# Order of TensorE's work in the expert rounds of a two-layer transformer kernel

## The chip, the cores and the metric

The kernel runs on one Trainium2 chip, as one program on 8 cores. The metric is the device time of the slowest core, in microseconds (us). Each core computes 256 tokens of the second layer's output; the cores don't exchange data.

## The reference, cut to what matters

Two layers, each an attention and a feed-forward part with modulation by a small vector. Only the feed-forward part of the second layer is touched by the change, and the last steps of the attention ahead of it. That part runs R = 4 rounds over E = 4 experts, each with a hidden width of 512:

```python
cur = x
for r in range(R):
    flat = cur.reshape(-1, h)
    logits = flat @ Wg[r] + bg[r]
    vals, idx = jax.lax.top_k(logits, TOPK)
    w = jax.nn.softmax(vals, axis=-1)
    cw = jnp.sum(jax.nn.one_hot(idx, E, dtype=flat.dtype) * w[..., None], axis=1)
    hmid = jax.nn.gelu(jnp.einsum('nh,ehf->enf', flat, W1) + b1[:, None, :])
    y = jnp.einsum('enf,efh->enh', hmid, W2) + b2[:, None, :]
    out = jnp.einsum('ne,enh->nh', cw, y)
    cur = cur + out.reshape(b, s, h)
```

All experts are computed for all tokens, and `cw` weighs them. A round needs the finished `cur` of the round before.

## The kernel before

The tokens of a core stand as 256 columns (`OWN`), the 128 channels as partitions. Five instruction streams are written out by hand, one per engine, and joined by semaphores (`wait_ge`, `then_inc`); each engine works its own list in order. No planner has a hand in the stretch that the change touches.

**A product in three parts.** For precision an operand is split into a high and a low part. A product of an expert is three matmuls into one bank: high weights by high input, low weights by high input, high weights by low input (lines 1108, 1109, 1112 in `product`). The input of a round is `CUR` with its high part `CTH` and its low part `CTL`; the hidden values have the high part `HMH` and the low part `HML`.

**A round on TensorE** (from line 1151). `up(x, e)` makes the four chunks of 128 hidden rows of expert e in banks 2 to 5: 12 matmuls. Each chunk waits until the gelus of the expert before have read its bank (`g_gelu`). Only the very first chunk of a round waits for `CTL` (`g_ctl`). `down(x, e)` sums the four chunks of the hidden values into bank 6 or 7: 12 matmuls, each chunk behind its low part (`g_low`), the last one raising `g_y`. `logits` are 4 small products; `spread_choice` are 16 products that copy the weights `CW` to all partitions, behind `g_cw`. The order in a round is up 0, logits, up 1, down 0, up 2, spreading, down 1, up 3, down 2, down 3.

**ScalarE** (`gelu`, line 1353 on) runs gelu twice per chunk from PSUM: L1360 into `HMF` (plain) and L1363 into `HMH` (high part). `HMF` has four places and waits for the low part of four chunks ago. `HMH` and `HML` have eight places, so an expert overwrites the one two before it, and ScalarE waits for the end of that expert's `down` first. Between the experts come one tanh (L1367) and two copies of the spread weights into `CWB` (L1374).

**VectorE** takes `HML` as the difference of `HMF` and `HMH` (`low`, L1725), works out the choice of experts (`choose`, `chosen`, L1698 to L1718), and weighs and adds an expert's output (`weigh`, L1733 and L1737, L1740, L1741). L1740 writes the next `CTH`, L1741 the next `CUR`, L1745 `CTL`. Its order in a round is low 0, choose, low 1, chosen, low 2, weigh 0, weigh 1, low 3, weigh 2, weigh 3.

**Ahead of the first round** TensorE has three short groups, each behind a step of VectorE: L1095, L1100, and the turning of the normalised tokens, L1104. VectorE then makes `CUR` (L1687), copies it to `CTH` (L1689) and subtracts (L1691).

**Zero products.** `idle_products` (L807) multiplies a tile of zeros into a bank that nobody reads at the time, 512 columns in bf16. It is called in two places of the first layer's stretch: 56 products behind the projections and 12 in the attention.

The wait that ScalarE has ahead of `HMH`, untouched by the change:

```python
                    if f == 0 and n >= 2:
                        act.wait_ge(s["g_y"], n - 1)
```

Of the kernel before, what the change touches and what calls it, by code (L numbers as in the profile page):

```python
# [15 lines left out]
P = 128  # L16
# [7 lines left out]
OWN = MINE * T  # L24
# [4 lines left out]
E1, F1, R1 = 4, 512, 4  # L29
# [375 lines left out]
def build(nc, io, out):  # L405
    ctx = ExitStack()
    with ctx:
# [103 lines left out]
        HMF = over.enter_context(nc.sbuf_tensor("HMF", [P, FC, OWN], F32))  # L511
# [289 lines left out]
        def _(pe):  # L801
# [291 lines left out]

            pe.wait_ge(s["dc_ready1"], 1)
# [6 lines left out]
            last.then_inc(s["o_psum1"], 1)  # L1101
            pe.wait_ge(s["g_normal"], 1)
# [4 lines left out]
            def product(o, wh, wl, xh, xl, start, stop, low_ready=None):  # L1107
                mm(o, wh, xh, start=start, stop=False)  # L1108
                mm(o, wl, xh, start=False, stop=False)  # L1109
                if low_ready:  # L1110
                    pe.wait_ge(*low_ready)
                return mm(o, wh, xl, start=False, stop=stop)  # L1112

            def up(x, e):
                for f in range(FC):
                    k = FC * (E1 * x + e) + f
                    if k >= FC:
                        pe.wait_ge(s["g_gelu"], k - FC + 1)
                    product(PS[:, 2 + f, 0:OWN], W1H[:, e, P * f:P * f + P], W1L[:, e, P * f:P * f + P], CTH[:, :], CTL[:, :],
                            True, True, (s["g_ctl"], x + 1) if e == 0 and f == 0 else None).then_inc(s["g_up"], 1)  # L1120

            def down(x, e):
# [3 lines left out]
                for f in range(FC):  # L1126
                    k = FC * n + f
                    pe.wait_ge(s["g_low"], k + 1)
                    last = product(PS[:, 6 + e % 2, 0:OWN], W2H[:, e, f, :], W2L[:, e, f, :], HMH[:, k % (2 * FC), :], HML[:, k % (2 * FC), :],
                                   f == 0, f == FC - 1)  # L1130
# [21 lines left out]
            for x in range(R1):  # L1152
                pe.wait_ge(s["g_cth"], x + 1)
# [5 lines left out]
                spread_choice(x)  # L1159
                down(x, 1)  # L1160
                up(x, 3)
# [8 lines left out]
        def _(act):  # L1170
# [182 lines left out]
            def gelu(x, e):  # L1353
                n = E1 * x + e
                for f in range(FC):
                    k = FC * n + f
                    act.wait_ge(s["g_up"], k + 1)
                    if k >= FC:
                        act.wait_ge(s["g_low"], k - FC + 1)
                    A(HMF[:, f, :], PS[:, 2 + f, 0:OWN], ACT.Gelu_apprx_tanh, bias=B1[:, e, f:f + 1])  # L1360
# [24 lines left out]
        def _(dve):  # L1385
# [300 lines left out]
            dve.wait_ge(s["g_turn"], 1)  # L1686
            V.tensor_scalar(CUR[:, :], PS[:, 7, 0:OWN], MODC[:, 1, 3:4], MODC[:, 1, 2:3], ALU.mult, ALU.add).then_inc(s["g_cur"], 1)  # L1687
            dve.wait_ge(s["g_cur"], 1)
            V.tensor_copy(CTH[:, :], CUR[:, :]).then_inc(s["g_cth"], 1)  # L1689
            dve.wait_ge(s["g_cth"], 1)  # L1690
# [323 lines left out]
```

## Time and profile before

| | us |
|---|---|
| median of 3 timed runs | 478.42 (476.29 to 478.70) |
| the profiled execution | 479.75 |
| its span on the slowest core (6) | 478.0 |
| spans of all cores | 468.3 to 478.0 |
| TensorE matmul busy, share | 387.2, 81% |
| VectorE busy, share | 314.7, 66% |
| ScalarE busy, share | 213.1, 45% |
| GpSimd busy, share | 101.3, 21% |

The profile is one execution, read on the slowest core. Times in its rows count from the start of that core's span. A matmul row gives the start, the modelled duration (several are in flight at once, so starts tell the pace), line, tiles and shape; in square brackets stands how long the engine had been idle and what ended that. The granted clock of TensorE is a share of 2.4 GHz: 1.00, or 0.50 for 1.2 GHz. The four rounds lie between 401 and 474 us on core 6.

### The profile page before, as it was taken

The page shows a single profiled execution, that of the slowest core. Times are in us where ns is not written, and L with a number is a line of the kernel's source. Part 1 is how long each engine was busy: PE and PEld are TensorE (multiplying, and loading weights), DVE is VectorE, ACT ScalarE, POOL GpSimd, SP SyncE. Part 2 cuts the span into 40 slices and gives each one's busy share as a digit, 9 for nine tenths or more (in the row PEclk, how much of TensorE's full clock was granted, in tenths as well). Part 3 has the DMA queues.
Part 4 walks back from the last instruction along what each step waited for, and adds up shares of the span by engine and source line. Part 5 has one row for each costly group of instructions (what it writes and reads, how often), then busy time and mean ns, then how long its engine had stood idle before and what let it go on. Part 6 is the DMA issues. An engine that isn't in the chain of part 4 may idle for free.

```text
span 478.0 us, 7253 instructions; the slowest of 8 cores (468.3 to 478.0 us)
## 1 busy us (share of the span) xinstructions
PE 387.2 (81%) x2506; PEld 210.5 (44%) x2506; DVE 314.7 (66%) x836; ACT 213.1 (45%) x410; POOL 101.3 (21%) x185
## 2 busy tenths in 40 slices
PE   1897896999999999998777897527888756988976
PEld 1442232233232347537345873201233115988965
DVE  4563762999898895784689548317788104766775
ACT  1240052556765853741223011120476762875864
POOL 4263148200003030320440043020222320000000
PEclk9997775999999999999889889565599785988899
DMA  7848400000000000003000110045002000000000
GB/s 194 175 111 142 110 3 1 9 7 12 6 8 1 8 2 1 8 2 53 0 1 0 33 36 4 1 73 102 29 5 85 10 6 1 1 1 1 2 1 11
DMA packets 13112, 15.01 MB, mean 31 GB/s; under 512 B 3027, under 2 KB 11987, under 8 KB 12564
## 3 DMA queue, kind: packets, MB, share of 16 engines
q1 hardware_dynamic: 12308, 13.87, 13.1%
q10 hardware_dynamic: 768, 0.68, 0.8%
q8 instruction: 20, 0.33, 0.3%
q14 instruction: 16, 0.13, 0.1%
HBM read 6.61 MB, written 0.13 MB: 14 GB/s over the span
## 4 chain that ended last, share of the span: by engine, by line
PE 51%; DVE 20%; issue 10%; ACT 6%; DMA 5%; POOL 5%; SPq 3%; POOLq 0%; ACTq 0%; DVEq 0%
PE PS L981 8%; PE PS L1044 7%; PE PS L908 6%; DVE NMA L1499 4%; PE PS L1037 3%; PE PS L950 3%; DVE X L1638 2%; PE PS L955 2%; PE PS L1112 2%; PE PS L1108 2%; DMA X<-x 2%; SPq L690 2%; PE PS L1109 2%; DVE NMB L1499 2%; PE PS L1147 2%
## 5 line engine op out<-in xcount | busy, mean ns | idle before, releaser
L1221 ACT ACTIVATE PB<-PS 128x1024 f32<-128x1024 f32 (+3 forms) x128 | 107.0, 866 | 56.0 <-PE PS L955 31.9
L908 PE MATMUL PS<-KT,QT 64*128 64x512 bf16 (+3 forms) x256 | 75.8, 386 | 21.6 <-DMA QT<-QP 10.5
L1496 DVE CUSTOM_DVE_ANT_0 CSV<-PS,CAUSAL 128x128 f32<-128x128 f32 (+3 forms) x128 | 56.1, 486 | 31.7 <-PE PS L908 31.0
L1499 DVE TENSOR_REDUCE NMA<-PS 128x1 f32<-128x512 f32 x96 | 60.0, 683 | 18.9 <-PE PS L908 18.8
L981 PE MATMUL PS<-PB,VA 128*32 128x256 f32 (+3 forms) x640 | 64.3, 477 | 2.0 <-ACT OT L1249 1.2
L908 PEld LDWEIGHTS PS<-KT,QT 64*128 64x128 bf16 x256 | 19.3, 95 | 84.9 <-issue 22.8
L1360 ACT ACTIVATE HMF<-PS,COLS 128x256 f32<-128x256 f32 x64 | 31.5, 492 | 28.3 <-PE PS L1112 28.2
L950 PE MATMUL PS<-QT,KT 64*128 64x512 bf16 (+3 forms) x192 | 38.8, 341 | 0.2
L1725 DVE TENSOR_TENSOR HML<-HMF,HMH 128x256 fp32r<-128x256 f32 x64 | 26.1, 424 | 18.9 <-ACT HMH L1363 18.7
L1044 PE MATMUL PS<-PROD,PK 128*128 128x128 f32 x256 | 31.9, 288 | 2.3 <-DVE PROD L1588 2.2
L1044 PEld LDWEIGHTS PS<-PROD,PK 128*128 128x128 f32 x256 | 31.1, 203 | 5.5 <-issue 5.5
L1363 ACT ACTIVATE HMH<-PS,COLS 128x256 fp32r<-128x256 f32 x64 | 31.7, 496 | 0.0
L1231 ACT ACTIVATE NMT<-PS 48x128 bf16<-48x128 bf16 (+1 forms) x12 | 3.2, 268 | 57.5 <-PE PS L915 57.3
L1108 PE MATMUL PS<-CTH,W1H 128*128 128x256 f32 x64 | 21.9, 342 | 4.9 <-DVE CTH L1740 3.6
L1499 DVE TENSOR_REDUCE NMB<-PS 128x1 f32<-128x512 f32 x32 | 20.0, 683 | 4.3 <-PE PS L908 4.3
L1112 PE MATMUL PS<-CTL,W1H 128*128 128x256 f32 x64 | 21.0, 329 | 1.1 <-DVE CTL L1745 1.1
L981 PEld LDWEIGHTS PS<-PB,VA 128*32 128x32 f32 x640 | 13.0, 110 | 20.2 <-issue 10.1
L1638 DVE SCALAR_TENSOR_TENSOR X<-PS,GW,X 128x128 f32<-128x128 f32 x64 | 17.6, 344 | 5.2 <-PE PS L1066 5.0
L1109 PE MATMUL PS<-CTH,W1L 128*128 128x256 f32 x64 | 20.6, 322 | 0.0
L1588 DVE TENSOR_TENSOR PROD<-SCR,QF 128x2048 f32<-128x2048 f32 x8 | 18.3, 2284 | 1.8 <-ACT SCR L1302 1.7
L1108 PE MATMUL PS<-HMH,W2H 128*128 128x256 f32 x64 | 19.1, 298 | 0.0
L955 PE MATMUL PS<-LATER,IDB 128*128 128x128 bf16 x128 | 19.0, 233 | 0.0
(247 smaller groups left out, 681.3 us busy)
## 6 DMA issues: line engine op xcount, KB each, us to landing
KT<-KP SPq DMA_DIRECT2D x40, 64.0 KB
CSV<-w SPq DMA_DIRECT2D x2, 1024.0 KB, 6.8
QT<-QP SPq DMA_DIRECT2D x22, 64.0 KB
PK<-small SPq DMA_DIRECT2D x1, 1125.5 KB, 22.1
CSV<-rope SPq DMA_DIRECT2D x1, 1024.0 KB, 16.2
PK<-first SPq DMA_DIRECT2D x1, 640.0 KB, 7.4
X<-x SPq DMA_DIRECT2D x2, 256.0 KB, 8.1
KT<-FILL SPq DMA_DIRECT2D x4, 128.0 KB, 11.5
```

What stands on the lines that cost most here:

```text
L908: mm(PS[:, b, 0:wide], queries, KT[r:r + 64, c, 2 * q + r2, 0:wide], start=True, stop=True).then_inc(s[f"mx_full{l}"], 1)
L950: last = mm(PS[:, at + a, q0:HALF], KT[r:r + 64, j // GT, 2 * q + r2, P * (j % GT):P * (j % GT) + P], QT[r:r + 64, h, 2 * q + r2, q0:HALF] ...
L981: last = mm(PS[out_rows:out_rows + 32, 6, q0:w], VA[:, v0:v0 + 32], moving, start=first, stop=g == len(gs) - 1)
L1044: last = mm(PS[:, b, 0:P], IDF, PROD[:, 2 + i, P * g:P * g + P], start=g == 0, stop=g == H - 1)
L1108: mm(o, wh, xh, start=start, stop=False)
L1109: mm(o, wl, xh, start=False, stop=False)
L1112: return mm(o, wh, xl, start=False, stop=stop)
L1221: A(PB[:, n % 6, :, q0:512], PS[:, at:at + 2, q0:512], ACT.Exp, scale=scale).then_inc(s[f"exp_done{l}"], 1)
L1360: A(HMF[:, f, :], PS[:, 2 + f, 0:OWN], ACT.Gelu_apprx_tanh, bias=B1[:, e, f:f + 1])
L1363: A(HMH[:, k % (2 * FC), :], PS[:, 2 + f, 0:OWN], ACT.Gelu_apprx_tanh, bias=B1[:, e, f:f + 1]).then_inc(s["g_gelu"], 1)
L1496: V.tensor_tensor_reduce(spill, PS[:, b, 0:wide], CAUSAL[:, 512 - wide:512], 1.0, LOWEST, ALU.add, ALU.max, dst)\
L1499: V.tensor_reduce(dst, PS[:, b, 0:wide], AX.X, ALU.max).then_inc(s[f"vector_read{l}"], 1)
```

## The change

- Order of a round on TensorE: `up(x, 3)` moves ahead of `down(x, 1)`.
- Order within `up(x, 0)`: first the two high products of all four chunks, then, behind `g_ctl`, the four low ones. In the other experts the products keep their order.
- Waits in `down`: the two high products of a chunk wait for `g_gelu` only, the low one for `g_low`.
- `HMF` gets eight places instead of four, and its wait reaches back eight chunks.
- `CTH` of the first round is written straight from PSUM instead of copied from `CUR`.
- Zero products: 14 behind the second attention, 10 behind L1100's group, and 4 ahead of each round's `up(x, 0)`.

```diff
+            idle_products(0, 14)
             pe.wait_ge(s["dc_ready1"], 1)
...
             last.then_inc(s["o_psum1"], 1)
+            idle_products(0, 10)
             pe.wait_ge(s["g_normal"], 1)
...
-            def product(o, wh, wl, xh, xl, start, stop, low_ready=None):
+            def product(o, wh, wl, xh, xl, start, stop, low_ready):
                 mm(o, wh, xh, start=start, stop=False)
                 mm(o, wl, xh, start=False, stop=False)
-                if low_ready:
-                    pe.wait_ge(*low_ready)
+                pe.wait_ge(*low_ready)
                 return mm(o, wh, xl, start=False, stop=stop)

+            def high_chunk(e, f):
+                o = PS[:, 2 + f, 0:OWN]
+                mm(o, W1H[:, e, P * f:P * f + P], CTH[:, :], start=True, stop=False)
+                mm(o, W1L[:, e, P * f:P * f + P], CTH[:, :], start=False, stop=False)
+
+            def low_chunk(e, f):
+                mm(PS[:, 2 + f, 0:OWN], W1H[:, e, P * f:P * f + P], CTL[:, :], start=False, stop=True).then_inc(s["g_up"], 1)
+
             def up(x, e):
+                n = E1 * x + e
+                if e == 0:
+                    if n:
+                        pe.wait_ge(s["g_gelu"], FC * n)
+                    for f in range(FC):
+                        high_chunk(e, f)
+                    pe.wait_ge(s["g_ctl"], x + 1)
+                    for f in range(FC):
+                        low_chunk(e, f)
+                    return
                 for f in range(FC):
-                    k = FC * (E1 * x + e) + f
-                    if k >= FC:
-                        pe.wait_ge(s["g_gelu"], k - FC + 1)
-                    product(...)
+                    pe.wait_ge(s["g_gelu"], FC * (n - 1) + f + 1)
+                    high_chunk(e, f)
+                    low_chunk(e, f)
...
                     k = FC * n + f
-                    pe.wait_ge(s["g_low"], k + 1)
+                    pe.wait_ge(s["g_gelu"], k + 1)
                     last = product(PS[:, 6 + e % 2, 0:OWN], W2H[:, e, f, :], W2L[:, e, f, :], HMH[:, k % (2 * FC), :], HML[:, k % (2 * FC), :],
-                                   f == 0, f == FC - 1)
+                                   f == 0, f == FC - 1, (s["g_low"], k + 1))
...
             for x in range(R1):
+                idle_products(2, 4)
                 pe.wait_ge(s["g_cth"], x + 1)
                 up(x, 0)
...
                 spread_choice(x)
+                up(x, 3)
                 down(x, 1)
-                up(x, 3)
                 down(x, 2)
...
-                    if k >= FC:
-                        act.wait_ge(s["g_low"], k - FC + 1)
-                    A(HMF[:, f, :], PS[:, 2 + f, 0:OWN], ACT.Gelu_apprx_tanh, bias=B1[:, e, f:f + 1])
+                    if k >= 2 * FC:
+                        act.wait_ge(s["g_low"], k - 2 * FC + 1)
+                    A(HMF[:, k % (2 * FC), :], PS[:, 2 + f, 0:OWN], ACT.Gelu_apprx_tanh, bias=B1[:, e, f:f + 1])
...
+            V.tensor_scalar(CTH[:, :], PS[:, 7, 0:OWN], MODC[:, 1, 3:4], MODC[:, 1, 2:3], ALU.mult, ALU.add).then_inc(s["g_cth"], 1)
             V.tensor_scalar(CUR[:, :], PS[:, 7, 0:OWN], MODC[:, 1, 3:4], MODC[:, 1, 2:3], ALU.mult, ALU.add).then_inc(s["g_cur"], 1)
+            dve.wait_ge(s["g_cth"], 1)
             dve.wait_ge(s["g_cur"], 1)
-            V.tensor_copy(CTH[:, :], CUR[:, :]).then_inc(s["g_cth"], 1)
-            dve.wait_ge(s["g_cth"], 1)
```

## Rows read from the trace of the kernel before

**Rows 1.** Spans and mean granted clock of the cores.

```profile
core 6: 478.0 us, clock 0.876
core 7: 474.2 us, clock 0.883
```

**Rows 2.** Waits of core 6, 400 to 478 us: who for whom, total us, times, longest.

```profile
ACT HMF L1360 <- PE PS L1112: 28.2, 12, 11.4
```

**Rows 3.** ScalarE on core 6: start, duration, instruction, [idle before, releaser].

```profile
402.54 0.48 ACT L1360 ACTIVATE HMF<-PS,COLS 128x256 f32<-128x256 f32 x1 [11.43 <-PE PS L1112]
...
457.81 0.47 ACT L1360 ACTIVATE HMF<-PS,COLS 128x256 f32<-128x256 f32 x1 [3.64 <-PE PS L1112]
...
463.53 0.32 ACT L1367 ACTIVATE TH<-TH 128x8 f32<-128x8 f32 x1
...
466.68 1.13 ACT L1374 ACTIVATE CWB<-PS 128x512 f32<-128x512 f32 x2
468.95 0.48 ACT L1360 ACTIVATE HMF<-PS,COLS 128x256 f32<-128x256 f32 x1 [1.13 <-PE PS L1112]
469.32 0.47 ACT L1363 ACTIVATE HMH<-PS,COLS 128x256 fp32r<-128x256 f32 x1
```

**Rows 4.** TensorE on core 6, fourth round and end, same columns.

```profile
456.52 0.39 PE L1108 MATMUL PS<-CTH,W1H 128*128 128x256 f32 x1 [1.22 <-DVE CTH L1740]
...
457.39 0.39 PE L1112 MATMUL PS<-CTL,W1H 128*128 128x256 f32 x1 [0.36 <-DVE CTL L1745]
...
465.07 2.05 PE L1147 MATMUL PS<-PK,CW 128*128 128x128 f32 x16 [0.64 <-DVE CW L1718]
466.88 0.36 PE L1108 MATMUL PS<-HMH,W2H 128*128 128x256 f32 x1
...
468.27 0.28 PE L1112 MATMUL PS<-HML,W2H 128*128 128x256 f32 x1
...
468.63 0.28 PE L1112 MATMUL PS<-CTL,W1H 128*128 128x256 f32 x1
...
474.32 0.44 PE L1166 MATMUL PS<-PK,CUR 128*128 128x128 f32 x2 [1.22 <-DVE CUR L1741]
```

**Rows 5.** VectorE on core 6, same columns.

```profile
401.07 0.29 DVE L1689 CAST CTH<-CUR 128x256 fp32r<-128x256 f32 x1
...
472.01 0.43 DVE L1725 TENSOR_TENSOR HML<-HMF,HMH 128x256 fp32r<-128x256 f32 x1 [0.30 <-ACT HMH L1363]
472.35 0.48 DVE L1733 SCALAR_TENSOR_TENSOR YS<-PS,COLS,CWB 128x256 f32<-128x256 f32 x1
...
473.84 0.42 DVE L1741 TENSOR_TENSOR CUR<-CUR,YS 128x256 f32<-128x256 f32 x1
```

**Rows 6.** TensorE on core 6 ahead of the first round, same columns.

```profile
393.85 1.22 PE L1095 MATMUL PS<-DCM,PK 64*128 64x256 f32 x2 [4.49 <-DVE DCM L1677]
395.58 1.22 PE L1100 MATMUL PS<-WOG,oT 128*128 128x128 f32 x4 [0.51 <-DVE oT L1680]
399.77 0.69 PE L1104 MATMUL PS<-PK,XN 128*128 128x128 f32 x2 [2.96 <-DVE XN L1418]
```

**Rows 7.** Stretches of core 6: length, busy us per engine, granted clock, DMA share, GB/s.

```profile
385.00:389.00 4.00, 3.21 (x50) 0.99 (x48) 0.00 (x0) 3.67 (x5) 1.17 (x1) 1.00 0.00 0
...
391.00:401.00 10.00, 3.13 (x8) 1.72 (x8) 3.82 (x12) 0.11 (x1) 0.72 (x1) 0.50 0.01 4
...
438.00:445.00 7.00, 6.70 (x31) 6.71 (x32) 4.23 (x18) 5.70 (x16) 0.00 (x0) 0.52 0.01 4
```

**Rows 8.** Zero products in TensorE's timeline, first core 6, then core 7.

```profile
27.63 12.25 PE L807 MATMUL PS<-STILL 128*128 128x512 bf16 x56
...
46.90 5.30 PE L807 MATMUL PS<-STILL 128*128 128x512 bf16 x12
```

**Rows 9.** The instruction that ends rounds 1 to 3, core 0, then core 6.

```profile
L1740 DVE TENSOR_TENSOR CTH<-CUR,YS x3: 425/425/425, 410.7 to 446.4; 128x256 fp32r<-128x256 f32 x3
...
L1740 DVE TENSOR_TENSOR CTH<-CUR,YS x3: 425/426/426, 419.1 to 456.0; 128x256 fp32r<-128x256 f32 x3
```

More of the change, by code:

```diff
@@ L510, in build @@
         HMH, HML = (over.enter_context(nc.sbuf_tensor(n, [P, 2 * FC, OWN], F32R)) for n in ("HMH", "HML"))
-        HMF = over.enter_context(nc.sbuf_tensor("HMF", [P, FC, OWN], F32))
+        HMF = over.enter_context(nc.sbuf_tensor("HMF", [P, 2 * FC, OWN], F32))
         CTH, CTL = (over.enter_context(nc.sbuf_tensor(n, [P, OWN], F32R)) for n in ("CTH", "CTL"))
@@ L1105, in _ @@
             last.then_inc(s["g_turn"], 1)
-            def product(o, wh, wl, xh, xl, start, stop, low_ready=None):
+            def product(o, wh, wl, xh, xl, start, stop, low_ready):
                 mm(o, wh, xh, start=start, stop=False)
                 mm(o, wl, xh, start=False, stop=False)
-                if low_ready:
-                    pe.wait_ge(*low_ready)
+                pe.wait_ge(*low_ready)
                 return mm(o, wh, xl, start=False, stop=stop)
-            def up(x, e):
-                for f in range(FC):
-                    k = FC * (E1 * x + e) + f
-                    if k >= FC:
-                        pe.wait_ge(s["g_gelu"], k - FC + 1)
-                    product(PS[:, 2 + f, 0:OWN], W1H[:, e, P * f:P * f + P], W1L[:, e, P * f:P * f + P], CTH[:, :], CTL[:, :],
-                            True, True, (s["g_ctl"], x + 1) if e == 0 and f == 0 else None).then_inc(s["g_up"], 1)
+            def high_chunk(e, f):
[4 more added lines that the diff above has]
+                mm(PS[:, 2 + f, 0:OWN], W1H[:, e, P * f:P * f + P], CTL[:, :], start=False, stop=True).then_inc(s["g_up"], 1)
+            def up(x, e):
+                n = E1 * x + e
[8 more added lines that the diff above has]
+                    return
+                for f in range(FC):
+                    pe.wait_ge(s["g_gelu"], FC * (n - 1) + f + 1)
+                    high_chunk(e, f)
+                    low_chunk(e, f)
             def down(x, e):
@@ L1724, in low @@
                     dve.wait_ge(s["g_gelu"], k + 1)
-                    V.tensor_tensor(HML[:, at, :], HMF[:, f, :], HMH[:, at, :].bitcast(F32), ALU.subtract).then_inc(s["g_low"], 1)
+                    V.tensor_tensor(HML[:, at, :], HMF[:, at, :], HMH[:, at, :].bitcast(F32), ALU.subtract).then_inc(s["g_low"], 1)
             def weigh(x, e):
```

## The prediction

> **What bounds the kernel now.** I looked first at the cores, because the time is that of the slowest: core 6 has 478.0 us, the next longest shown 474.2 [rows 1]. The profiled execution took 479.75 us for that span, so 1.75 us lie around it; the three timed runs have a median of 478.42 us, 1.33 us less. The change touches only what follows the last attention product, the last 90 us, so I read that stretch on core 6.
>
> The waits of that stretch say who waits: ScalarE stood 28.2 us for up-products (11.4 us of it once, ahead of the first round) [rows 2]. But idle time isn't a bound by itself, so I followed round four, the least disturbed, step by step. Its chain is:
> - TensorE starts the up-products when `CTH` is there, at 456.52; the third product waits for `CTL` and starts at 457.39; the first gelu starts at 457.81 [rows 3, 4].
> - ScalarE then works through experts 0 and 1 without a break to the tanh at 463.53: two gelus per chunk, 16 instructions, 0.357 us each. This part is bound by ScalarE [rows 3].
> - The tanh feeds `CW`, for which TensorE waits 0.64 us; the 16 spreading products run from 465.07 to the next product at 466.88 [rows 4].
> - Then come 12 down-products of expert 1 (466.88 to 468.27 by their starts) and three up-products of expert 3, whose last is issued at 468.63 and releases the gelu at 468.95. ScalarE had finished the two `CWB` copies at 467.81 and stood 1.13 us. This part is bound by TensorE [rows 3, 4].
> - The eight gelus of expert 3 end just ahead of the last low part, which VectorE begins at 472.01. Behind it VectorE alone counts: two weighings, last `CUR` at 473.84 [rows 5].
>
> On a core with a quiet clock a round takes 17.85 us (core 0: 410.7 to 446.4 is two rounds); on core 6 the same two rounds took 36.9, 1.2 more [rows 9]. In the second of them TensorE ran at a granted clock of 0.52 for seven microseconds, so mostly at 1.2 GHz [rows 7].
>
> **Part 1, the order: expert 3's up ahead of expert 1's down.** It looks like a gain, since 1.13 us of ScalarE's idle time end in `up(3)`. Follow both instructions of the first chunk. After the spreading products, 12 up-products run from 466.88 to 468.27, the places that `down(1)` had. Their banks are free: the last gelu of expert 2 is over before the `CWB` copies end. The third is done by about 467.5, so the gelu into `HMF` starts when the copies end, at 467.8 instead of 468.95. But L1362 is unchanged: the gelu into `HMH` waits for `g_y` at n - 1. For expert 3 that is the end of `down(1)`, because `HMH` and `HML` have eight places and expert 3 overwrites expert 1's. `down(1)` now follows all 12 up-products: products 13 to 24 are issued at 0.12 us each, the last at 468.27 + 12 x 0.12 = 469.71. With the latency of row 468.63 to 468.95 (0.32 us) ScalarE goes on at 470.03. Before, that instruction started at 469.32 [rows 3, 4]. So one 1.13 us wait is traded for one of about 1.9 us an instruction later, and the round ends **0.71 us later**. Check: before, 15 products and one gelu stood between spreading and `HMH`; now it is 24 products. Nine more products are 1.08 us, less 0.36 for the gelu, is 0.72.
>
> What is late next? Low parts, `down(2)`, `down(3)` and weighing keep their distance from the last gelu. VectorE's `weigh(1)` also comes later, and `low(3)` is queued behind it. Two weighings and one adding take 472.35 to 473.84, so one of each about 1.0 [rows 5]: VectorE is free at 471.0, ahead of the second chunk's gelu end at 471.2, so only the first low part is late and nothing waits for it. The doubled `HMF` frees a wait on `g_low`, but ScalarE's idle time here is put down to TensorE, 28.2 us [rows 2]: nothing. At 1.2 GHz a product takes 0.22 (31 in 6.7 us [rows 7]), and the nine extra ones cost 9 x 0.22 - 0.36 = 1.6.
>
> **Part 2, high products first at the seam.** Before: two high products, the wait for `CTL`, one low product; the first gelu 1.29 us after TensorE's start. Now: eight high products from 456.52. Twelve products after a pause took 1.39 us from first to last start (466.88 to 468.27), 0.20 for the first step and then 0.12 each, so the eighth is issued at 457.44 and the first low one at 457.56, against 457.39: +0.17, less the 0.11 by which a product just after a wait takes longer (0.39 against 0.28), **+0.1 us** [rows 4]. The three other chunks come 0.6 us earlier, which ScalarE can't use.
>
> **Part 3, finer waits in `down`.** The two high products of a chunk no longer wait for its low part. Only the last chunk could profit. There the third product must wait for the low part anyway, and the last weighing waits for VectorE's own queue (about 1.0 us of the previous weighing and adding) longer than for TensorE's three products. The 64 added waits are nearly all fulfilled when reached, and the pace of 0.12 us holds across such waits now. Nothing.
>
> **Part 4, zeros at the seams between rounds.** Four zero products of 512 columns: 12.25/56 = 0.22 us each at 2.4 GHz, 5.30/12 = 0.44 at 1.2 GHz [rows 8]. Queued behind the last down-product, 0.9 us lie in the 1.2 us in which TensorE waits for `CTH`. Free at 2.4 GHz; at 1.2 GHz 1.76 us, some 0.5 late, and the eight high products lie behind. What they can bring is the long half-clock stretch: up to -1.2 us on a core that had one, nothing on a quiet core.
>
> **Part 5, zeros ahead of the first round, and `CTH` straight from PSUM.** Now TensorE idles from 389.4 to 393.85 and the granted clock is 0.50 from 391 to 401 [rows 6, 7]. With 14 zeros (3.1 us) and 10 zeros (2.2 us) in gaps of 4.5 and 3.0 us, three groups could run at 2.4 GHz. The pair of 128-column turns costs 0.69 us slow (L1104) and 0.44 fast (L1166): -0.25 [rows 4, 6]. The groups L1095 and L1100, 1.22 us each with twice the columns, I take at -0.5 each, an estimate from that pair. `CTH` no longer waits for the copy (0.29 and its start): -0.3 [rows 5]. The four zeros before `up(0)` end about when `CTH` does at 2.4 GHz: 0. First gelu after `CTH`: before 402.54 - 401.36 = 1.18 (no wait for `CTL` there), now 1.4: +0.2 [rows 3, 5]. Sum **-1.3 us** if the clock is held.
> If it falls as it does now (from about 390.8): six zeros run fast and eight at 0.44, L1095 starts 0.5 late; the 10 zeros then take 4.4 us and push L1104 another 1.3; the last four push the start of `up(0)` by 1.0; less 0.3 for `CTH`; nine products instead of three at 0.22 each before the first gelu, +1.3. That is +3.9, less what a returning clock spares. I take **+2.5**. Which value? On the record the clock stayed at 1.00 through the early 56 zeros, and on another core 12 zeros ran entirely at the low level [rows 8]. The start now is like the first, with full clock when the zeros begin [rows 7]; I take the clock held on most cores.
> The Trainium skill, TensorE: Matmul & The Clock Gate, part 1 (the HAM clock gate), says that the throttled level is the default, and that activity releases it. By that alone the clock is held throughout and the -1.3 and -1.2 come in full, which is the base of the second rival. The trace agrees with the direction: the clock fell in the idle time after 389.4 [rows 6, 7].
>
> **The sum.** Order: 4 x 0.7 = 2.8. Highs first: 3 x 0.1 = 0.3. Start: -1.3. On a quiet core +1.8. On core 6 also -1.2 for the long stretch, and about -0.4 for its slow first round (18.2 us instead of 17.85): +0.2. Core 7 would go from 474.2 to 476.0 and stay below core 6. So this execution would go from 479.75 to 479.95. A median run is shorter and has less clock loss to win back; between +0.2 and +1.8 I take +1.0 on 478.42: **479.4 us**. With 1.2 us for the scatter of the timed runs beside +0.2 and +1.8, this case alone spans 477.4 to 481.4.
>
> **Rivals.**
> 1. *The zeros become the wait* (slower). Mechanism of part 5: at 1.2 GHz 24 zeros stand in TensorE's order ahead of real products. It decides where the clock falls before L1095; below that the 14 zeros are hidden. Since the slowest of eight cores counts, one core is enough. Start +2.5, rounds +3.1, less 1.6 on a core like 6: +4, 482.4 us. For it: the low-level zeros of core 7 [rows 8]. Against it: full clock as they begin. Chance 0.25.
> 2. *The clock is the gain, the order costs nothing* (faster). If my wait on `g_y` is hidden (say TensorE issues `down(1)` early enough), the rest is -1.3 - 1.6 + 0.3 = -2.6: 475.8 us. Against it: the sum of 24 products. Chance 0.12.
> 3. *The half clock meets the 24 products.* With part 1's chain a stretch at 1.2 GHz behind the spreading costs 24 x (0.22 - 0.12) = 2.4 us a round; one or two rounds on the slowest core: 481.8 to 484.2 us. Now such stretches lie behind the seams, where ScalarE covers half of them. Chance 0.08.
> 4. *The change does nothing measurable where it aims*: high-first and finer waits are in my sum at +0.3 and 0 already. It is part of the forecast.
>
> **How the numbers follow.** Forecast 0.55. A measurement here tells about 0.5%, 2.4 us, from no change: 476.0 to 480.8. Forecast 0.02 / 0.48 / 0.05 (faster, same, slower); rival 1: 0 / 0.05 / 0.20; rival 2: 0.07 / 0.05 / 0; rival 3: 0 / 0.03 / 0.05. Sums 0.09, 0.61, 0.30. The range 476.2 to 482.6 leaves out rival 2's end and rival 3's.
>
> **What would show it.** Part 1: ScalarE's wait moves from `HMF` (0.7 to 1.1 us per round) to `HMH` of expert 3, 1.7 to 2 us, once per round, ended by the last product of `down(1)`; quiet rounds of 18.6 instead of 17.85 us. Part 2: the first gelu 1.4 us behind TensorE's start. Part 3: unchanged 1.83 us from the start of the last low part to that of the last `CUR`. Part 4: fewer stretches at 0.50 behind the seams. Part 5: L1095's group near 0.7 us and no product of the start released by zeros. The forecast is wrong if rounds stay at 17.85, or if the turns start late behind zeros.

## The result and the profile after

The changed kernel takes 480.19 us (median of 16 runs) against 479.01 us for the kernel before in 16 runs: ratio 1.0043, interval 1.0025 to 1.0062, so +2.1 us with 1.2 to 3.0. That is slower, but by about half a per cent; the medians by themselves differ by 1.2 us. In some executions of either kernel the cores of one die ran at a lower clock and took up to 508 us: ratios, intervals and mean spans leave these out here and below, the medians do not. The forecast was 479.4 us on a base of 478.42, that is +1.0 us. The profiled execution took 479.27 us; the spans of its cores lie between 473.7 and 477.5 us.

The spans of the cores, after:

```profile
core 2: 477.5 us, clock 0.890
...
core 7: 477.5 us, clock 0.902
```

They answer to [rows 1]. No core stands out any more as core 6 did, and none is as early as the 468.3 us of before. Averaged over the eight cores and the runs the span was 475.5 us after; before it was 473.0 to 474.0 in four series. The slowest core lies 3.0 us above that mean now, 3.3 to 4.2 before.

The waits of core 2, 385 to 478 us (who for whom, total us, times, longest), which answer to [rows 2]:

```profile
ACT HMF L1378 <- PE PS L1121: 21.3, 4, 10.1
...
ACT HMH L1381 <- PE PS L1113: 7.6, 4, 1.9
DVE YS L1751 <- PE PS L1113: 7.1, 4, 1.8
...
PE PS L1117 <- DVE CTH L1758: 1.7, 3, 0.6
```

ScalarE's wait for the up-products happens 4 times, no longer 12 as on core 6 before (8 on core 3 before), and a new one of 1.9 us has come in each round: `HMH`, ended by L1113, the down-products. TensorE's own wait for `CTH` is 0.6 us a seam, since zeros fill the rest. Now round four step by step, ScalarE on core 2 first, which answers to [rows 3]:

```profile
456.62 0.47 ACT L1378 ACTIVATE HMF<-PS,COLS 128x256 f32<-128x256 f32 x1 [3.71 <-PE PS L1121]
...
462.35 0.34 ACT L1385 ACTIVATE TH<-TH 128x8 f32<-128x8 f32 x1
...
466.47 0.47 ACT L1378 ACTIVATE HMF<-PS,COLS 128x256 f32<-128x256 f32 x1
...
468.84 0.48 ACT L1381 ACTIVATE HMH<-PS,COLS 128x256 fp32r<-128x256 f32 x1 [1.90 <-PE PS L1113]
```

And TensorE on core 2, against [rows 4]:

```profile
455.25 0.38 PE L1117 MATMUL PS<-CTH,W1H 128*128 128x256 f32 x1 [0.57 <-DVE CTH L1758]
...
463.89 2.05 PE L1164 MATMUL PS<-PK,CW 128*128 128x128 f32 x16 [0.63 <-DVE CW L1736]
465.69 0.36 PE L1117 MATMUL PS<-CTH,W1H 128*128 128x256 f32 x1
...
468.52 0.28 PE L1113 MATMUL PS<-HML,W2H 128*128 128x256 f32 x1
```

The gelu into `HMF` of expert 3 starts without a wait at 466.47. The next instruction, into `HMH`, waits 1.90 us, until `down(1)` has issued its last product at 468.52. From the first product behind the spreading to that gelu it is 468.84 - 465.69 = 3.15 us; the prediction had 470.03 - 466.88 = 3.15. From TensorE's start of the round to the first gelu it is 1.37 us (before 1.29; predicted 1.4). Counted from the tanh, the gelu into `HMF` comes 4.12 us behind it (before 463.53 to 468.95, 5.42), and the one into `HMH` 6.49 (before 463.53 to 469.32, 5.79): the first is 1.3 us earlier, the second 0.7 later.

VectorE at the end of the last round, against [rows 5]:

```profile
471.54 0.43 DVE L1743 TENSOR_TENSOR HML<-HMF,HMH 128x256 fp32r<-128x256 f32 x1 [0.30 <-ACT HMH L1381]
...
473.37 0.42 DVE L1759 TENSOR_TENSOR CUR<-CUR,YS 128x256 f32<-128x256 f32 x1
```

1.83 us from one start to the other, as before. TensorE ahead of the first round, core 2, against [rows 6]:

```profile
388.88 3.20 PE L807 MATMUL PS<-STILL 128*128 128x512 bf16 x14
...
393.43 0.70 PE L1096 MATMUL PS<-DCM,PK 64*128 64x256 f32 x2 [1.36 <-DVE DCM L1695]
394.64 0.71 PE L1101 MATMUL PS<-WOG,oT 128*128 128x128 f32 x4 [0.51 <-DVE oT L1698]
395.19 2.32 PE L807 MATMUL PS<-STILL 128*128 128x512 bf16 x10
398.32 0.44 PE L1106 MATMUL PS<-PK,XN 128*128 128x128 f32 x2 [0.81 <-DVE XN L1436]
```

The two groups took 1.22 us each before and take 0.70 and 0.71 now, the turning 0.44 instead of 0.69, and none of the three is held by zeros. The stretch from there to the end, on the same core (columns as in [rows 7]):

```profile
388.00:473.00 85.00, 75.00 (x520) 62.13 (x520) 53.61 (x167) 53.87 (x143) 1.41 (x2) 1.00 0.01 1
```

That is a granted clock of 1.00 for 85 us. On two of the eight cores it dipped once, behind the group L1101. This is core 1, a stretch first and then TensorE's timeline:

```profile
391.00:395.00 4.00, 4.00 (x14) 1.59 (x13) 1.93 (x8) 0.00 (x0) 0.72 (x1) 0.57 0.00 0
```

```profile
389.31 0.70 PE L1096 MATMUL PS<-DCM,PK 64*128 64x256 f32 x2 [1.34 <-DVE DCM L1695]
...
391.06 4.01 PE L807 MATMUL PS<-STILL 128*128 128x512 bf16 x10
394.91 0.38 PE L1106 MATMUL PS<-PK,XN 128*128 128x128 f32 x2
```

There ten zeros take 4.01 us instead of 2.32, and the turning starts behind them without having waited for VectorE.

**The measure used below.** Arrival at the stretch differs from core to core and from run to run: `DCM` starts between 388.8 and 393.0 us here. So I split what follows on every core into the start (from VectorE's `DCM` instruction to the first gelu) and the rounds (from there to the start of the last `CUR` instruction). A quiet round is one from `CTH` start to `CTH` start at full clock. Each row of the table is one profiled execution; the last two columns set the mean of its eight cores against before (79.2 us) and, where a kernel ran several times, the mean of all cores' spans in all its runs against the runs of before on the same chip (for after, against all four series of before).

| kernel | start | quiet round | start + rounds, mean | against before | mean span against before |
|---|---|---|---|---|---|
| before | 9.15 | 17.81 | 79.2 | | |
| after | 7.84, two cores 8.49 | 18.60 | 80.6 | +1.4 | +1.5 to +2.5 |
| e1_swap_only | 9.15 | 18.51 | 82.8 | +3.6 | +2.4 |
| e2_swap_undone | 7.84 to 8.49 | 17.89 | 77.9 | -1.3 | -1.5 |
| e11_coarse_waits | 7.84 to 8.51 | 18.60 | 80.8 | +1.6 | |
| e3_no_zeros | 10.10 | 18.60 | 83.6 | +4.4 | +4.8 |
| e9_no_zeros_old_highs | 9.32 | 18.52 | 83.3 | +4.1 | |
| e7_start_zeros_only | 7.87 to 8.53 | 18.60 | 82.1 | +2.9 | |
| e8_seam_zeros_only | 10.74, two cores 10.1 and 10.2 | 18.60 | 83.1 | +3.9 | |
| e6_twelve_places | 7.84 to 8.49 | 17.95 | 78.2 | -1.0 | |
| e4_chunk_early | 7.84 to 8.49 | 17.18 | 74.9 | -4.3 | -4.0 |
| e5_early_old_highs | 7.84 to 8.49 | 17.08 | 74.7 | -4.5 | -3.6 |
| e10_eighteen_zeros | 7.84 | 17.10 | 74.5 | -4.7 | -4.4 |
| e12_copied_cth | 7.64, two cores 8.2 and 8.3 | 17.09 | 75.0 | -4.2 | -4.1 |

### The profile page after: what moved, and what is told of

It reads as the page before. It is cut to its first block, busy times and chain, and to the rows that moved or that the text cites. A ratio compares the mean times of both kernels' runs of the same rounds, so it can differ in the third digit from the quotient of the medians.

```text
span 477.5 us, 7329 instructions; the slowest of 8 cores (473.7 to 477.5 us)
## 1 busy us (share of the span) xinstructions
PE 396.7 (83%) x2546; PEld 210.3 (44%) x2546; DVE 313.1 (66%) x836; ACT 212.4 (44%) x410; POOL 101.3 (21%) x185
## 4 chain that ended last, share of the span: by engine, by line
PE 49%; DVE 22%; issue 10%; ACT 7%; POOL 4%; DMA 4%; SPq 3%; ACTq 0%; POOLq 0%; DVEq 0%
PE PS L981 8%; PE PS L908 7%; PE PS L1044 7%; DVE NMA L1517 4%; PE PS L1037 4%; PE PS L950 3%; PE PS L955 3%; SPq L690 3%; ACT HMH L1381 2%; DVE X L1656 2%; DVE NMB L1517 2%; PE PS L1164 2%; DVE HML L1743 1%; ACT HMF L1378 1%; DMA KT<-KP 1%
## 5 line engine op out<-in xcount | busy, mean ns | idle before, releaser
L908 PEld LDWEIGHTS PS<-KT,QT 64*128 64x128 bf16 x256 | 19.5, 95 | 85.8 <-issue 23.4
L1378 ACT ACTIVATE HMF<-PS,COLS 128x256 f32<-128x256 f32 x64 | 34.6, 540 | 21.3 <-PE PS L1121 21.3
L1381 ACT ACTIVATE HMH<-PS,COLS 128x256 fp32r<-128x256 f32 x64 | 35.0, 547 | 7.6 <-PE PS L1113 7.6
L807 PE MATMUL PS<-STILL 128*128 128x512 bf16 x108 | 27.2, 407 | 0.0
L1117 PE MATMUL PS<-CTH,W1H 128*128 128x256 f32 x64 | 20.1, 323 | 3.9 <-DVE CTH L1758 1.7
L1113 PE MATMUL PS<-HML,W2H 128*128 128x256 f32 x64 | 19.3, 302 | 0.0
L1037 PE MATMUL PS<-PROD,PK 128*128 128x256 f32 x64 | 17.3, 432 | 1.7 <-DVE PROD L1577 1.7
## 6 DMA issues: line engine op xcount, KB each, us to landing
PK<-small SPq DMA_DIRECT2D x1, 1125.5 KB, 17.9
```

What stands on the lines that cost most here:

```text
L908: mm(PS[:, b, 0:wide], queries, KT[r:r + 64, c, 2 * q + r2, 0:wide], start=True, stop=True).then_inc(s[f"mx_full{l}"], 1)
L1037: last = mm(PS[:, b, 0:256], IDF, PROD[:, 0, 256 * d:256 * d + 256], start=d == 0, stop=d == HD - 1)
L1378: A(HMF[:, k % (2 * FC), :], PS[:, 2 + f, 0:OWN], ACT.Gelu_apprx_tanh, bias=B1[:, e, f:f + 1])
L1381: A(HMH[:, k % (2 * FC), :], PS[:, 2 + f, 0:OWN], ACT.Gelu_apprx_tanh, bias=B1[:, e, f:f + 1]).then_inc(s["g_gelu"], 1)
```

## The experiments

The expectations name two theories in their own words. What they had to settle: whether the order costs 0.7 us a round, and by which wait; what the zeros give; and whether the order can be had without its price.

### The order alone, on the kernel before, and taken back in the kernel after

```diff
                 spread_choice(x)
-                down(x, 1)
                 up(x, 3)
+                down(x, 1)
```

> The kernel before with nothing changed but the order: expert 3's up-products ahead of expert 1's down-products. Theory A (expert 3's gelu into HMH waits for the end of down(1), which now has 24 products ahead of it instead of 15 and a gelu): quiet rounds 18.5 us instead of 17.82, ScalarE's wait ahead of HMH about 1.9 us once per round, the whole about 2.8 us longer than before, with the half-clock stretches of before. Theory B (the longer round comes from the new things at the seam, eight high products and zeros in TensorE's order, or from the added waits): rounds stay at 17.8 us, no change in time.

481.75 us against 479.53, ratio 1.0045 (1.0015 to 1.0075). Quiet rounds take 18.51 us. The waits of ScalarE on core 1, from 390 us on:

```profile
ACT HMF L1360 <- PE PS L1112: 25.1, 8, 11.4
ACT HMH L1363 <- PE PS L1112: 6.2, 4, 1.8
```

The wait on `HMH` is there with nothing but the order changed. The other way round:

```diff
                 spread_choice(x)
-                up(x, 3)
                 down(x, 1)
+                up(x, 3)
```

> The changed kernel with the old order (down(1), then up(3)); zeros, high products first, finer waits and eight places of HMF stay. Theory A: rounds 17.9 us (18.61 less 0.71), clock held through the rounds, the time about 2.8 us under the changed kernel and 0.7 us under before: ratio to before 0.998. Theory B: rounds stay near 18.6 us, ratio to before 1.004.

477.65 us, ratio 0.9967 (0.9938 to 0.9996). ScalarE on core 2 shows 8 waits on `HMF`, as core 3 of before does, and none on `HMH`; under it the `CTH` instruction that ends rounds 1 to 3:

```profile
ACT HMF L1378 <- PE PS L1121: 26.8, 8, 10.8
```

```profile
L1758 DVE TENSOR_TENSOR CTH<-CUR,YS x3: 424/425/425, 418.4 to 454.2; 128x256 fp32r<-128x256 f32 x3
```

Two rounds in 35.8 us, so 17.9 each, against 18.6 with the new order. Both directions give 0.70 to 0.71 us a round. Everything else in the change together is worth a gain (1.5 us on the mean core); the order eats more than it.

### The finer waits and eight places of HMF, taken back

```diff
             def product(o, wh, wl, xh, xl, start, stop, low_ready):
+                pe.wait_ge(*low_ready)
                 mm(o, wh, xh, start=start, stop=False)
                 mm(o, wl, xh, start=False, stop=False)
-                pe.wait_ge(*low_ready)
...
                     k = FC * n + f
-                    pe.wait_ge(s["g_gelu"], k + 1)
...
-                    if k >= 2 * FC:
-                        act.wait_ge(s["g_low"], k - 2 * FC + 1)
-                    A(HMF[:, k % (2 * FC), :], PS[:, 2 + f, 0:OWN], ACT.Gelu_apprx_tanh, bias=B1[:, e, f:f + 1])
+                    if k >= FC:
+                        act.wait_ge(s["g_low"], k - FC + 1)
+                    A(HMF[:, f, :], PS[:, 2 + f, 0:OWN], ACT.Gelu_apprx_tanh, bias=B1[:, e, f:f + 1])
```

> The changed kernel with the coarse waits again: each chunk of a down waits for its low part before its first high product, and HMF has four places. If neither the finer waits nor the eight places matter, rounds stay at 18.6 us and the last weighing starts 1.0 us behind the one before it, as now. If the finer waits are worth what the two high products take, rounds are up to 0.3 us longer.

Rounds of 18.59 to 18.60 us on every core, the same as with them (18.60 to 18.62). In this one execution they are worth nothing.

### The zeros: all of them, each place, and the high products with them

```diff
-            idle_products(0, 14)
             pe.wait_ge(s["dc_ready1"], 1)
...
-            idle_products(0, 10)
             pe.wait_ge(s["g_normal"], 1)
...
             for x in range(R1):
-                idle_products(2, 4)
                 pe.wait_ge(s["g_cth"], x + 1)
```

> The changed kernel without any of the three kinds of zeros in the second layer (14, 10, and 4 per round). If zeros pay for themselves (theory A): from the start of the DCM step to the first gelu about 9.0 us instead of 7.8, half-clock stretches behind the seams again on about half the core-rounds, a round with a long one 1 to 1.5 us longer, and the whole about 1.5 to 2.5 us over the changed kernel: ratio to before 1.008. If the zeros do nothing or cost (theory B): the same or shorter than the changed kernel, ratio 1.004 or less, quiet rounds shorter than 18.6.

483.58 us, ratio 1.0100 (1.0060 to 1.0141). The start took 10.10 us on all cores, where 9.0 was expected, more than the 9.15 of before. Half-clock stretches are back: 11 of the 24 rounds 2 to 4 took 19.0 to 19.6 us. Core 0, TensorE at the seam behind round one, then the stretches on both sides of it:

```profile
418.77 0.39 PE L1115 MATMUL PS<-CTH,W1H 128*128 128x256 f32 x1 [1.45 <-DVE CTH L1755]
419.23 0.41 PE L1116 MATMUL PS<-CTH,W1L 128*128 128x256 f32 x1
...
420.30 1.05 PE L1119 MATMUL PS<-CTL,W1H 128*128 128x256 f32 x4
```

```profile
415.00:418.00 3.00, 2.32 (x14) 1.63 (x12) 2.46 (x7) 1.43 (x4) 0.00 (x0) 1.00 0.00 0
419.00:423.00 4.00, 4.00 (x22) 3.95 (x21) 1.32 (x4) 2.25 (x7) 0.00 (x0) 0.57 0.00 0
```

TensorE had stood 1.45 us, and behind that the clock is 0.57. The first low product starts 1.53 us after the first high one; at full clock that is about 1.05 (on core 2 of after 455.25 to 456.30). That round took 19.21 us. To part the zeros from the order of the products, the same kernel with the old order of high and low products:

```diff
                     for f in range(FC):
                         high_chunk(e, f)
-                    pe.wait_ge(s["g_ctl"], x + 1)
-                    for f in range(FC):
+                        if f == 0:
+                            pe.wait_ge(s["g_ctl"], x + 1)
                         low_chunk(e, f)
```

> The changed kernel without the second layer's zeros and with the high products in the old order (two high, the wait for CTL, one low, chunk by chunk); the order of up(3) and down(1) is that of the change. It prices high products first at the low clock, against the kernel that only lacks the zeros. If eight high products at 0.21 us each are what cost there: DCM to the first gelu 8.85 us instead of 10.10, rounds 18.53 us with a quiet clock, and a half-clock stretch of three microseconds behind a seam costs nothing again instead of 0.6 (long ones about 1.1 to 1.3, as in the swap-only run). If the high products first are neutral: 10.1 us and 19.2 us as without zeros.

The start took 9.32 us, not 8.85. So highs first cost 10.10 - 9.32 = 0.78 us at the start when the clock is low, and `CTH` straight from PSUM, the only other change of the start that is left, brought nothing: 9.32 is 0.17 *more* than before. Core 3, VectorE and then TensorE:

```profile
398.00 0.55 DVE L1702 TENSOR_SCALAR CTH<-PS,MODC 128x256 fp32r<-128x256 f32 x1 [0.79 <-PE PS L1104]
...
399.10 0.43 DVE L1706 TENSOR_TENSOR CTL<-CUR,CTH 128x256 fp32r<-128x256 f32 x1
```

```profile
399.58 0.58 PE L1119 MATMUL PS<-CTL,W1H 128*128 128x256 f32 x1
```

The high products start earlier, but the first low one cannot start ahead of `CTL`, and `CTL` waits for both `CTH` and `CUR`, which are now two passes over PSUM of about 0.55 us instead of one and a copy of 0.29 [rows 5]. In the rounds the two kernels don't differ clearly (73.5 us against 74.0 from first gelu to end, mean of the cores, one execution each). But their half-clock stretches do. In e3_no_zeros 12 of the 24 seams had one, none longer than 3.4 us; in e9_no_zeros_old_highs 23 had one, and 10 of these were 6.8 us long and cost 0.8 to 1.3 us. What a short one costs depends on the order of the products: one that began 0.5 us behind `CTH` cost 0.2 us with the old order (e9_no_zeros_old_highs, core 0, last round, 18.72 us), one that began 0.6 us behind it 0.85 us with the high products first (e3_no_zeros, core 0, last round, 19.45 us). In the kernel before, the short ones cost nothing. Core 0, whose round with this stretch took 17.81 us:

```profile
431.00:435.00 4.00, 4.00 (x23) 4.00 (x23) 2.72 (x11) 4.00 (x13) 0.00 (x0) 0.57 0.00 0
```

Next, zeros ahead of the first round only:

```diff
             for x in range(R1):
-                idle_products(2, 4)
                 pe.wait_ge(s["g_cth"], x + 1)
```

> The changed kernel with the 14 and 10 zeros of the start, without the four at each seam. From DCM to the first gelu 7.8 us, or 8.5 on cores whose clock dips behind L1101's group; the first round unchanged. Rounds two to four 18.6 us, but with half-clock stretches behind about half the seams and then 19.2 us: with high products first even a short one costs 0.6. If seam zeros do nothing: all rounds 18.6.

Starts of 7.87 and 8.5 us as in the kernel after, but 14 of 24 seams have a half-clock stretch behind them, as many as before. A round with one takes up to 19.57 us. Core 1, the stretch behind its first seam:

```profile
418.00:422.00 4.00, 3.55 (x17) 3.55 (x18) 1.58 (x4) 1.43 (x4) 0.00 (x0) 0.59 0.02 4
```

And zeros at the seams only:

```diff
-            idle_products(0, 14)
             pe.wait_ge(s["dc_ready1"], 1)
...
-            idle_products(0, 10)
             pe.wait_ge(s["g_normal"], 1)
```

> The changed kernel with the four zeros ahead of each round, without the 14 and 10 of the start. The clock is at 0.50 when the first round begins, the four zeros take 1.7 us behind the turns and end about 1 us after CTH: DCM to the first gelu 11.0 us instead of 10.1 without any zeros. Rounds two to four 18.6 us on all cores. If a few zeros never cost: 10.1 us.

The opposite picture: 18.58 to 18.61 us in all 24 rounds, and the start at 10.74 us on six cores, 10.1 and 10.2 on the others. TensorE on core 7:

```profile
398.51 0.69 PE L1104 MATMUL PS<-PK,XN 128*128 128x128 f32 x2 [2.96 <-DVE XN L1434]
398.99 1.91 PE L807 MATMUL PS<-STILL 128*128 128x512 bf16 x4
400.34 0.78 PE L1115 MATMUL PS<-CTH,W1H 128*128 128x256 f32 x1
```

Four zeros at half clock take 1.91 us and hold the first high product, which has no wait of its own: 10.74 - 10.10 = 0.64 us, where 1.0 had been estimated. Zeros ahead of the start and zeros at the seams each do their own part of the work.

### The order without its price

Twelve places for `HMH` and `HML`, so that expert 3 overwrites nothing that `down(1)` reads:

```diff
-        HMH, HML = (over.enter_context(nc.sbuf_tensor(n, [P, 2 * FC, OWN], F32R)) for n in ("HMH", "HML"))
+        HMH, HML = (over.enter_context(nc.sbuf_tensor(n, [P, 3 * FC, OWN], F32R)) for n in ("HMH", "HML"))
...
-                    if f == 0 and n >= 2:
-                        act.wait_ge(s["g_y"], n - 1)
+                    if f == 0 and n >= 3:
+                        act.wait_ge(s["g_y"], n - 2)
```

To make room, `CTH`, `CTL`, `CWB` and `YS` stand at another place in SBUF in this run.

> The changed kernel with twelve places for HMH and HML, so that expert 3 overwrites what two experts back is not needed for: its wait reaches back one down further and is over long before. The order is that of the change. Theory A (the wait on down(1) is what lengthens the round): no wait ahead of HMH; but VectorE has weigh(1), behind down(1), ahead of low(3), which now is late next: lows 469.9 to 471.2 in the times of the changed kernel's round four, rounds 18.0 us. If the wait were no cause: 18.6. If nothing else were late next: 17.5.

475.22 us in one execution. The wait on `HMH` is gone, yet a round takes 17.95 us, only 0.65 less. VectorE on core 1, at the end of round four, with ScalarE's last gelu of that round:

```profile
465.47 0.48 DVE L1753 SCALAR_TENSOR_TENSOR YS<-PS,COLS,CWB 128x256 f32<-128x256 f32 x1 [1.77 <-PE PS L1115]
465.52 0.54 ACT L1383 ACTIVATE HMH<-PS,COLS 128x256 fp32r<-128x256 f32 x1
465.99 0.42 DVE L1757 TENSOR_TENSOR CUR<-CUR,YS 128x256 f32<-128x256 f32 x1
466.45 1.43 DVE L1745 TENSOR_TENSOR HML<-HMF,HMH 128x256 fp32r<-128x256 f32 x4
467.80 0.48 DVE L1753 SCALAR_TENSOR_TENSOR YS<-PS,COLS,CWB 128x256 f32<-128x256 f32 x1
```

This is the next wait in line. ScalarE is no longer held, but VectorE has `weigh(1)` ahead of `low(3)` in its order, and `weigh(1)` stands 1.77 us for `down(1)`. All four low parts of expert 3 then come in one run of 1.43 us, from 466.45 on, when the last gelu is over. That this order costs what is left is read from the rows; no run turned it round.

The other cure gives ScalarE a piece to work on and leaves `down(1)` early: one chunk of `up(3)` ahead of the spreading, where TensorE waits for `CW` anyway, and the rest behind `down(1)`.

```diff
-            def up(x, e):
+            def up(x, e, chunks=range(FC)):
...
-                for f in range(FC):
+                for f in chunks:
...
                 up(x, 2)
+                up(x, 3, range(1))
                 spread_choice(x)
-                up(x, 3)
                 down(x, 1)
+                up(x, 3, range(1, FC))
                 down(x, 2)
```

> The changed kernel with the first chunk of up(3) ahead of the spreading products, in the time in which TensorE waits for CW, then spreading, down(1), and the other three chunks of up(3). Theory A: the gelu into HMH of expert 3 waits only for 12 products behind the spreading and starts 1.4 us earlier in each round; spreading starts 0.1 us late at most; rounds 17.25 us; four rounds 5.5 us under the changed kernel, about 474.7 us, ratio to before 0.992. If the end of the round is bound by something else (VectorE's weighing or TensorE's 45 products behind spreading), rounds between 17.3 and 17.9.

475.96 us, ratio 0.9917 (0.9887 to 0.9946), rounds of 17.16 to 17.20 us (expected 17.25). TensorE on core 6, and ScalarE's wait on `HMH` there:

```profile
458.70 0.39 PE L1117 MATMUL PS<-CTH,W1H 128*128 128x256 f32 x1 [0.21 <-ACT HMH L1382]
459.15 2.02 PE L1164 MATMUL PS<-PK,CW 128*128 128x128 f32 x16
460.93 0.36 PE L1110 MATMUL PS<-HMH,W2H 128*128 128x256 f32 x1
...
462.32 0.28 PE L1113 MATMUL PS<-HML,W2H 128*128 128x256 f32 x1
```

```profile
ACT HMH L1382 <- PE PS L1113: 1.8, 4, 0.5
```

The gelu into `HMF` has its chunk when the `CWB` copies end, and `down(1)` is over 12 products behind the spreading, not 24, so the wait on `HMH` is 0.5 us instead of 1.9. That is 1.42 us a round against after and 0.6 against before. Then the old order of high and low products on top of it (the edit of e9_no_zeros_old_highs):

> The kernel with the first chunk of up(3) ahead of spreading, and the high products in the old order again (two high, the wait for CTL, one low, then chunk by chunk). With the clock held by the zeros, the early eight high products cost 0.08 us per seam (first gelu 1.43 us after CTH in the changed kernel, 1.35 before) and nothing ahead of the first round, where CTL is there in time: rounds 17.09 instead of 17.17 us, the whole 0.3 us less, ratio to before 0.991. If the high products first are worth something at the held clock, rounds get longer than 17.2.

474.76 us against 477.90, ratio 0.9935 (0.9912 to 0.9958). Rounds of 17.08 us: the high products first cost 0.1 us a round at full clock. In this start the dip behind L1101's group was still there on three cores. So 18 zeros instead of 14 ahead of `dc_ready1`:

```diff
-            idle_products(0, 14)
+            idle_products(0, 18)
```

> The best version so far (first chunk of up(3) ahead of spreading, old order of high and low products, all zeros) with 18 instead of 14 zeros behind the second attention. They end about 0.6 us before L1096's operand is there, so TensorE idles 0.5 us instead of 1.35. If the dip of the clock behind L1101's group comes from that idle time, it is gone on all cores and DCM to the first gelu is 7.84 us everywhere instead of 8.5 on three to five cores of eight; rounds 17.09; time 0.3 us less at most, ratio to before 0.991 to 0.993. If the dip comes from the pauses behind (0.5 and 0.8 us), 8.5 us stays on some cores.

474.29 us against 478.47, ratio 0.9897 (0.9865 to 0.9928): **faster than before by 1.0%**, the lowest ratio of all runs, though its interval overlaps those of the other versions with the early chunk. The start is 7.84 us on all eight cores. TensorE on core 4 (the trace kept 17 records of the 18 zeros):

```profile
390.33 3.83 PE L807 MATMUL PS<-STILL 128*128 128x512 bf16 x17 [0.16 <-issue]
394.66 0.70 PE L1096 MATMUL PS<-DCM,PK 64*128 64x256 f32 x2 [0.50 <-DVE DCM L1696]
...
401.61 0.38 PE L1121 MATMUL PS<-CTL,W1H 128*128 128x256 f32 x1 [0.48 <-DVE CTL L1710]
```

The idle time ahead of L1096 is 0.50 us instead of 1.35, and no core shows the dip. The last row is the product that releases the first gelu: it waits for `CTL`. Last, `CTH` copied from `CUR` as before, in that version:

```diff
-            V.tensor_scalar(CTH[:, :], PS[:, 7, 0:OWN], MODC[:, 1, 3:4], MODC[:, 1, 2:3], ALU.mult, ALU.add).then_inc(s["g_cth"], 1)
             V.tensor_scalar(CUR[:, :], PS[:, 7, 0:OWN], MODC[:, 1, 3:4], MODC[:, 1, 2:3], ALU.mult, ALU.add).then_inc(s["g_cur"], 1)
-            dve.wait_ge(s["g_cth"], 1)
             dve.wait_ge(s["g_cur"], 1)
+            V.tensor_copy(CTH[:, :], CUR[:, :]).then_inc(s["g_cth"], 1)
+            dve.wait_ge(s["g_cth"], 1)
```

> The version with eighteen zeros, with CTH of the first round copied from CUR again, as before the change. If the first gelu is bound by CTL (which is ready 1.51 us after VectorE starts on the turned tokens when CTH is written straight from PSUM, and 1.32 us when it is copied), DCM to the first gelu is 7.65 us instead of 7.84, rounds 17.09, the whole 0.2 us less: ratio to before 0.988 to 0.993, which can't be told from the version without this edit by the clock on the wall, only by the trace. If the first gelu is bound by CTH, it is 8.1 us.

477.09 us against 479.79, ratio 0.9914 (0.9879 to 0.9948). On six cores the start took 7.64 us, as expected: writing `CTH` from PSUM costs 0.2 us. On the whole kernel that is too little to see. Cores 0 and 1 of the profiled execution ran at another clock, which is told at the end.

## Why the prediction was right or wrong

**Part 1, the order: right, in size and cause.** Predicted a first gelu 1.15 us earlier (measured 1.3) and a round 0.71 us longer by 24 products between the spreading and `HMH`. Measured +0.70 (e1_swap_only) and -0.71 (e2_swap_undone), 3.15 us for the 24 products, and the new wait with its releaser in both. e6_twelve_places confirms the cause from the side of the wait: with more places it vanishes, and the round is 0.65 us shorter. The step "`weigh(1)` also comes later, and nothing waits for it" held as well, but only because ScalarE was late too: once it was not, the low parts behind `weigh(1)` became the wait.

**Part 2, highs first: right at full clock, mis-stated beyond it.** The term +0.1 a seam was +0.1 (e5_early_old_highs against e4_chunk_early). At the low clock of the start the same edit cost 0.78 us (e3_no_zeros against e9_no_zeros_old_highs). The price stood only inside the fallback case of part 5, as nine products instead of three for +1.3; it was overstated there. (The terms of that case add up to +3.8, where +3.9 is written.) A short half-clock stretch behind a seam, free in the kernel before, also costs something with the high products first, which the prediction left out. Zeros and highs first thus belong together: without the zeros the start is slower than before the change.

**Part 3: right**, nothing (e11_coarse_waits).

**Part 4, zeros at the seams: right on the clock, and free.** 0 of 24 seams had a half-clock stretch, against 14 of 24 before and 14 of 24 in e7_start_zeros_only. Quiet rounds are 18.60 us with the zeros (e8_seam_zeros_only) and without (e3_no_zeros). What they brought over the kernel before is small, because 11 of its 14 stretches lay where they cost nothing.

**Part 5, the start: the sum right, two of its terms wrong, in part by luck.** Predicted -1.3, measured 9.15 to 7.84 = -1.31. But `CTH` straight from PSUM, credited with -0.3, costs 0.2 where `CTL` decides (e12_copied_cth, e9_no_zeros_old_highs): the step looked at when `CTH` comes and not at `CTL`, which bounds the first gelu and now waits for two passes over PSUM. The two groups L1096 and L1101 gave 0.52 and 0.51, as estimated, and the turning 0.25. These three are 1.28 of the 1.31 us. Behind the turning the prediction had -0.3 for `CTH` and +0.2 for the first gelu. The first of these costs 0.2; what paid for it are the first products of the round at full clock, about 0.2 us: e12_copied_cth, with the old way of `CTH` and of the products, starts 9.15 - 7.64 = 1.51 us earlier than before, 0.23 more than the three groups. Highs first cost nothing in this start (7.84 in e4_chunk_early and in e5_early_old_highs). So -0.3 came out as +0.2, and +0.2 as about -0.2: two misses of opposite sign left the sum where it was.

**The sum.** A quiet core was predicted at +1.8; it took 79.19 - 0.56 = 78.63 before (9.15 + 69.48) and 80.41 now (7.84 + 72.57), +1.78. **The step that failed is the last one**: the credit for regained clock, by which I took +1.0, the middle between a quiet core and core 6. Only 3 of the 8 cores of before had a long stretch (6.8 us) behind a seam, and a fourth effect, the slow first round of core 6, was one core's too. On the mean core the regained clock is 0.56 us (before, 70.04 instead of 69.48 in the rounds), and the dip of two cores gives 0.17 of it back: 0.4 us of credit, not the 0.8 that the midpoint gave, and +1.4 us. The spans of all runs show +1.5 to +2.5 for the mean core, the measured ratio +1.2 to +3.0 for the slowest. My +1.0 lies just outside the interval of the ratio, +1.4 and the quiet core's +1.8 inside; the difference of the medians, 1.2, lies between. Which of these two holds for the slowest core isn't settled by intervals that wide. A reason for the higher one, argued and not shown, is that what core is the slowest hangs mostly on its arrival: `DCM` started between 385.5 and 393.4 us before, 7.9 us apart, where a stretch cost 1.3. Core 6 of the profiled execution was both the latest to arrive and slow in the rounds, and I gave that case half the weight.

**The rivals.** Rival 1, zeros become the wait, occurred in a small form: the clock dipped behind L1101 and not ahead of L1095, on two cores, for 0.65 us and not 2.5. What it would cost if the clock were low was seen in e8_seam_zeros_only, 0.64 us for four zeros. Rival 2 needed the order to cost nothing, and it costs 0.7 a round. Rival 3 was never seen: even in e1_swap_only, without the new zeros, the stretches lay at the seams, and long rounds took 19.5 to 19.8 us, +1.0 to +1.3, as before, not +2.4.

The Trainium skill, TensorE: Matmul & The Clock Gate, part 1 (the HAM clock gate), was cited for activity releasing the throttled level. The runs agree: full clock for 85 us with zeros in the gaps, half clock without; the dip of two cores behind L1101 is the exception.

Not tried: the early chunk together with twelve places, the order of `weigh(1)` and `low(3)` turned round, and other numbers of zeros than 14 and 18.

## What to carry to other kernels

When work on an in-order engine is moved ahead, follow *every* instruction of the engine that it feeds, the ones that wait for a buffer to be overwritten too: here the first gelu came 1.3 us earlier and the second 0.7 us later. Move the smallest piece that the consumer needs, into a wait of the engine that issues it: one chunk gave -0.6 us a round against the kernel before, where four gave +0.7. Zero products that end ahead of their operand hold the clock for nothing, but they are safe only as long as the clock is held, and an edit that puts more real products ahead of the first result depends on them.

## What the runs showed of the hardware

**Short idle times were enough.** The half-clock stretches of e3_no_zeros and e7_start_zeros_only began behind seams in which TensorE had stood 1.4 to 1.5 us, those of before behind 1.2 us. On core 0 of e3_no_zeros it was at work for 2.32 of the 3.00 us shown ahead of the seam, and all the time behind it. Filling 0.9 us of that with zeros kept 1.00 in 48 of 48 seams (after, e8_seam_zeros_only). In the start, 18 zeros, which leave 0.50 us instead of 1.35 ahead of L1096, took the dip away on all eight cores, where two to five cores had it with 14 zeros. Whether the shorter idle time or the more zeros ahead of it did that, no run parts.

**A third level of the clock.** In e12_copied_cth cores 0 and 1 ran at 0.81 in the start and most of the rounds; no core of the other 13 profiled executions shows that level. Core 0, two stretches (columns as in [rows 7]):

```profile
399.00:418.00 19.00, 18.51 (x128) 17.12 (x128) 12.60 (x39) 13.90 (x38) 0.00 (x0) 0.81 0.00 1
446.00:470.00 24.00, 20.85 (x158) 18.87 (x158) 17.69 (x51) 15.62 (x42) 0.00 (x0) 1.00 0.00 1
```

There the start took 8.2 and 8.3 us instead of 7.64 and a round 18.10 instead of 17.09, until the clock came back. The Trainium skill, TensorE: Matmul & The Clock Gate, part 1 (seeing it yourself), tells of a limiter at 13/16, which is 0.81, that takes the whole die. The level agrees. Its reach doesn't here: cores 2 and 3 of the same die ran their rounds in 17.07 to 17.09 us, the time of full clock, and the measurement decides. What set it off in this execution is open.
